# Routing of an attention and mixture-of-experts kernel, moved batch by batch into the attention loop

**Profiler page.** The page is one execution under the profiler, slowest core; times in us unless marked ns, Lnnn a source line. Parts: engine busy times, 40 slices in busy tenths (PEclk is TensorE's granted clock), DMA queues, the critical chain, the costliest instruction groups (busy, mean ns, idle before and its releaser), DMA issues.

```text
span 726.3 us, 13212 instructions
## 1 busy us (share of the span) xinstructions
PE 642.8 (89%) x4134; PEld 393.7 (54%) x4134; DVE 439.5 (61%) x1165; ACT 288.3 (40%) x483; POOL 342.1 (47%) x455
## 2 busy tenths in 40 slices
PE   8998999999999999998797799947999999999930
PEld 5585344444444444453234677834777777777720
DVE  3498888867887688865345676213555555555515
ACT  2413456645655466645763311101222222222215
POOL 6594223322323233322241477771665666666644
PEclk9999999999999999998797899977999999999975
DMA  6576525250807100060000134462666676666658
GB/s 225 135 176 135 160 79 139 99 167 1 250 15 199 24 5 1 22 146 19 0 3 1 62 109 170 168 220 72 104 112 107 107 116 109 107 111 106 106 106 285
DMA packets 53042, 77.64 MB, mean 107 GB/s; under 512 B 6187, under 2 KB 47827, under 8 KB 52059
## 3 DMA queue, kind: packets, MB, share of 16 engines
q1 hardware_dynamic: 37699, 56.08, 27.4%
q0 software_dynamic: 14448, 19.31, 16.2%
q10 hardware_dynamic: 832, 1.44, 0.6%
HBM read 42.68 MB, written 33.74 MB: 105 GB/s over the span
## 4 chain that ended last, share of the span: by engine, by line
PE 66%; DVE 13%; POOL 9%; issue 5%; DMA 4%; ACT 1%; SPq 1%; ACTq 0%; DVEq 0%; POOLq 0%
PE S2P L1077 13%; PE PVP L833 11%; PE S1P L803 9%; PE S1P L1090 9%; POOL expert_rows L539 9%; PE S2P L824 8%; DVE NM L1180 6%; PE S1P L806 3%; PE S2P L1022 2%; PE MIS L909 2%; PE MIS L933 2%; DMA acc<-ATT,QS 2%; DMA XT<-in_xT 1%; PE MIS L1069 1%; PE PVP L1069 1%
## 5 line engine op out<-in xcount | busy, mean ns | idle before, releaser
L1180 DVE TENSOR_REDUCE NM<-S1P 128x1 f32<-128x384 f32 (+2 forms) x352 | 203.2, 600 | 69.9 <-PE S1P L806 63.2
L640 ACT ACTIVATE ATT<-S2P 128x1024 f32<-128x1024 f32 (+1 forms) x192 | 163.5, 881 | 74.1 <-PE S2P L824 71.5
L551 POOL DMA_INDIRECT acc<-ATT,QS x79 | 123.0, 1557 | 88.8 <-DVE ATT L1445 72.9
L528 POOL COPY VC<-VA 128x8 f32<-128x8 f32 x128 | 24.5, 192 | 233.1 <-ACT ATT L640 232.8
L803 PE MATMUL S1P<-KS,QS 72*128 72x256 bf16 (+1 forms) x472 | 122.3, 302 | 5.5 <-DVE NM L1180 4.9
L824 PE MATMUL S2P<-QS,KS 75*128 75x512 bf16 (+1 forms) x352 | 102.4, 370 | 8.0 <-ACT ATT L640 7.9
L1077 PE MATMUL S2P<-W,ATT 128*128 x316 | 108.7, 467 | 0.4 <-DVE ATT L1430 0.4
L833 PE MATMUL PVP<-ATT,VC 128*32 128x512 f32 (+3 forms) x1024 | 98.5, 463 | 0.0
L803 PEld LDWEIGHTS S1P<-KS,QS 72*128 72x128 bf16 x472 | 42.1, 97 | 90.4 <-DVE NM L1180 67.2
L694 ACT ACTIVATE ATT<-S2P 128x176 f32<-128x176 f32 x79 | 25.0, 317 | 153.8 <-PE S2P L1077 153.8
L806 PE MATMUL S1P<-MQ,IDB 128*128 128x128 bf16 (+1 forms) x352 | 83.9, 238 | 0.0
(11 more groups left out here) (219 smaller groups left out, 793.8 us busy)
## 6 DMA issues: line engine op xcount, KB each, us to landing
QS<-expert_rows SPq DMA_DIRECT2D x79, 136.5 KB, 2.5
QS<-q_parts SPq DMA_DIRECT2D x21, 384.0 KB
W<-in_w SPq DMA_DIRECT2D x2, 3168.0 KB, 12.8
W<-acc SPq DMA_DIRECT2D x16, 256.0 KB, 5.6
q_parts<-W SPq DMA_DIRECT2D x12, 256.0 KB, 5.8
QS<-in_w SPq DMA_DIRECT2D x1, 2816.0 KB
expert_rows<-PADX SPq DMA_DIRECT2D x17, 136.5 KB, 2.6
k_parts<-W SPq DMA_DIRECT2D x24, 96.0 KB, 7.0
```

Of the source, the lines that this page charges most:

```text
L551: nc.gpsimd.indirect_dma_start(acc[n % 2], bass.IndirectOffsetOnAxis(XS[n % BUFS][:, D:D + 1].bitcast(U32), 0), YS[n % 4], None, compute_o ...
L640: nc.scalar.activation(dst, src, ACT.Exp, scale=SCALE).then_inc(exp_done, 1)
L1180: nc.vector.tensor_reduce(NM[:, q, s % G * GH + h0:s % G * GH + h0 + nh], banks[i % len(banks)][:, 0:nh * w].rearrange("p (h k) -> p h k", ...
```

**Starting point.**

| what | value |
|---|---|
| time, median of 3 runs | 729.95 us (729.36 to 731.36) |
| the profiled execution's own time | 728.02 us |
| its span | 726.3 us |
| PE busy | 642.8 us (89%) |
| DVE busy | 439.5 us (61%) |
| ACT busy | 288.3 us (40%) |
| POOL busy | 342.1 us (47%) |

**Reference program.**

```python
scores = jnp.einsum('bhqd,bhkd->bhqk', q, k)
scores = jnp.where(causal, -jnp.inf, scores)
attn = jax.nn.softmax(scores / jnp.sqrt(jnp.float32(HD)), axis=-1)
ctx = jnp.einsum('bhqk,bhkd->bhqd', attn, v)
...
x = _layernorm(x + attention)                  # over the last axis
...
scores = jax.nn.sigmoid(xt @ gate_w.T)         # per token, 16 experts
group_scores = scores.reshape(T, 4, 4).max(axis=-1)
_, gidx = jax.lax.top_k(group_scores, 2)
_, idx = jax.lax.top_k(masked, 4)
w = scores at idx; w = w / w.sum(axis=-1, keepdims=True)
...
g = jax.nn.silu(h1) * h3 * combine[:, :, None]
y = jnp.einsum('tei,edi->td', g, W2)
z = jax.nn.silu(xt @ Ws1.T) * (xt @ Ws3.T) @ Ws2.T
x = _layernorm(x + y + z)
```

**Patch.** The 16 token tiles are routed in five portions: batches 0, 1 and 2, and the last batch in two halves. Statistics, normalisation, transposes, logits, choice of experts and places of a batch are put into the loop, one small VectorE instruction behind each reduction of a score tile (`beside`), those of batch 2 and of the first half of batch 3 into groups 26 to 31. The square root becomes a logarithm and an exponential, with one Newton step on GpSimd. From group 21 on GpSimd sends token rows inside the loop, two in a group and then one, 16 in all; the other 48 come behind the loop. In the last six groups VectorE instead of ScalarE evicts PVP. The shared expert's output is stored batch by batch. The diff, cut to its core; `choose`, `weigh` and `place_step` have the instructions of `choose`, `weigh` and `place` before, picked by a number k.

```diff
+LAST = NB - 1
+ROUTES = tuple((QT * r, QT) for r in range(LAST)) + ((QT * LAST, 2), (QT * LAST + 2, 2))
+HALF, TAIL = LAST, LAST + 1
+PAIR_AT = {12: 0, 13: 1, 20: 2, 21: 3}
+LOGITS_AT = {13: 0, 21: 1}
+PLACES_AT = {19: 0, 27: 1}
...
+def rows_sent(s):
+    return 2 * min(5, max(0, s - 21)) + max(0, s - 26)
...
+            def shared_out(b):
+                sp.wait_ge(sh_yused, QT * (b + 1))
+                sp.dma_start(acc[0][b * T:(b + 1) * T, :].rearrange("(t p) d -> p t d", p=P),
+                             SHO[:, QT * b:QT * (b + 1), :]).then_inc(res_out, 16)
...
+            for b in range(LAST):
+                shared_out(b)
...
+            for n in range(4):
+                rows_load(n)
+            shared_out(LAST)
...
+            def send_row(i):
+                t, j = divmod(i, TOPK)
+                pool.wait_ge(pu_ready, t // QT + 1 + t // (NT - 2))
+                nc.gpsimd.indirect_dma_start(xs_d, bass.IndirectOffsetOnAxis(PU[:, t, j:j + 1], 0),
+                                             X1E[:, t, :], None).then_inc(rows_in, 16)
...
+            def deviation(r):
+                pool.wait_ge(std_ready, r + 1)
+                ts = slice(RT[r].t0, RT[r].t0 + RT[r].n)
+                nc.gpsimd.tensor_scalar(SD[:, ts], MV[:, ts, 1], EPS, -0.5, ALU.add, ALU.mult).then_inc(newton, 1)
+                nc.gpsimd.tensor_tensor(SHIFT[:, ts], RSTD[:, ts], RSTD[:, ts], ALU.mult).then_inc(newton, 1)
+                pool.wait_ge(newton, 4 * r + 2)
+                nc.gpsimd.tensor_tensor(SHIFT[:, ts], SHIFT[:, ts], SD[:, ts], ALU.mult).then_inc(newton, 1)
+                pool.wait_ge(newton, 4 * r + 3)
+                nc.gpsimd.tensor_scalar(SHIFT[:, ts], SHIFT[:, ts], 1.5, None, ALU.add).then_inc(newton, 1)
+                pool.wait_ge(newton, 4 * r + 4)
+                nc.gpsimd.tensor_tensor(RSTD[:, ts], RSTD[:, ts], SHIFT[:, ts], ALU.mult).then_inc(rstd_ready, 1)
...
+                    if b and g == 2 and kt == 3 or s == NB * G - 3 and kt == 2:
+                        deviation(b - 1 if g == 2 else HALF)
+                    i = rows_sent(s) + kt // 2
+                    if kt % 2 and i < rows_sent(s + 1):
+                        send_row(i)
+            deviation(TAIL)
+            for i in range(rows_sent(NB * G), TJ):
+                send_row(i)
...
+            def rough(r):
+                act.wait_ge(var_ready, r + 1)
+                ts = slice(RT[r].t0, RT[r].t0 + RT[r].n)
+                nc.scalar.activation(SD[:, ts], MV[:, ts, 1], ACT.Ln, bias=EPSC[:, 0:1]).then_inc(act_step, 1)
+                act.wait_ge(act_step, r + 1)
+                nc.scalar.activation(RSTD[:, ts], SD[:, ts], ACT.Exp, scale=-0.5).then_inc(std_ready, 1)
...
-                    if k == 3 and s == NB * G - 5:
-                        act.wait_ge(var_ready, NB - 1)
-                        nc.scalar.activation(SD[:, 0:4 * NB - 4], MV[:, 0:4 * NB - 4, 1], ACT.Sqrt,
-                                             bias=EPSC[:, 0:1]).then_inc(std_ready, 1)
-                        nc.scalar.preload_act_table(ACT.Exp)
-                    if k == 3 and s == NB * G - 1:
-                        scores(0, S1P[1])
+                    if k == 4 and s in PAIR_AT:
+                        copy_pair(PAIR_AT[s], MIS)
+                    if k == 2 and b and g == 2:
+                        rough(b - 1)
+                    if k == 4 and s == NB * G - 4:
+                        scores(2, S1P[1])
+                    if k == 2 and s == NB * G - 3:
+                        rough(HALF)
+                    if k == 4 and last:
+                        scores(HALF, S1P[0])
                 if not last:
                     exps(s + 1, 0)
-                act.wait_ge(pv_done, s * 4 + 8)
-                act.wait_ge(ctxT_ready, s + 1)
-                nc.scalar.activation(PVS[:, :], PVP[:, :], ACT.Copy).then_inc(pvs_ready, 1)
...
+                    if s in PLACES_AT:
+                        pe.wait_ge(norm_done, s + 1)
+                        places(PLACES_AT[s], MIS)
...
+                    if s == NB * G - 5:
+                        transpose_pair(4)
+                    if s == NB * G - 4:
+                        logits(2, S1P[1])
+                    if s == NB * G - 2:
+                        places(2, S1P[1])
+                        transpose_pair(6)
+                    if s == NB * G - 1:
+                        logits(HALF, S1P[0])
                     pv(s, 0)
-                    if max_half is not None:
-                        maxima(max_half, s)
+                    if s == NB * G - 5:
+                        transpose_pair(5)
+                    if s == NB * G - 4:
+                        oproj(LAST, 0, S1P[0])
+                        oproj(LAST, 1, S1P[0])
                     s2_tile(s, 5)
                     ahead(0)
                     pv(s, 1)
-                    if NB * G - 4 <= s < NB * G - 1:
-                        pair(2 * (s - NB * G + 4))
+                    if max_half is not None:
+                        maxima(max_half, s)
                     pv(s, 2)
-                    if NB * G - 4 <= s < NB * G - 1:
-                        pair(2 * (s - NB * G + 4) + 1)
...
+                    if s in LOGITS_AT:
+                        logits(LOGITS_AT[s], MIS)
...
+                if s in LOGITS_AT:
+                    pe.wait_ge(score_ready, LOGITS_AT[s] + 1)
+                elif s in PAIR_AT:
+                    pe.wait_ge(x1T_copied, PAIR_AT[s] + 1)
+                if s in PLACES_AT:
+                    pe.wait_ge(pu_ready, PLACES_AT[s] + 1)
...
-                if s == NB * G - 1:
-                    pe.wait_ge(x1T_copied, PAIRS_A)
-                    logits(0, TA, S1P[1])
                 group(s)
-            places(0, TGP[1][:, 0:TA * E])
-            pe.wait_ge(score_ready, 1)
-            for piece in range(4):
-                oproj(NB - 1, piece, S1P[piece // 2])
-            pe.wait_ge(oproj_used, 2 * NB)
+            pe.wait_ge(pu_ready, LAST)
+            for piece in range(2, 4):
+                oproj(LAST, piece, S1P[1])
...
+            places(HALF, TGP[1])
+            units(0, 2)
+            transpose_pair(NT // 2 - 1)
+            units(2, 4)
+            logits(TAIL, MIS)
+            units(4, 7)
+            places(TAIL, MIS, QT * E)
...
+                    beside(s, i - s1_before(s))
+                if s == NB * G - 6:
+                    for k in range(17, 21):
+                        choose(1, k)
+                    for k in range(4):
+                        weigh(1, k)
+                    normalise(2)
+                if s == NB * G - 5:
+                    place(1, MIS)
+                    copy_pair(4)
+                    copy_pair(5)
+                if s == NB * G - 4:
+                    residual(LAST, 0, S1P[0])
+                    for k in range(5):
+                        statistics(HALF, k)
+                if s == NB * G - 3:
+                    for k in range(21):
+                        choose(2, k)
+                    for k in range(4):
+                        weigh(2, k)
+                if s == NB * G - 2:
+                    place(2, S1P[1])
+                    normalise(HALF)
+                    copy_pair(6)
+                if s >= S1_LAST:
+                    dve.wait_ge(pv_done, s * 4 + 8)
+                    dve.wait_ge(ctxT_ready, s + 1)
+                    nc.vector.tensor_copy(PVS[:, :], PVP[:, :]).then_inc(pvs_ready, 1)
...
+            def choose(r, k):
...
+            def beside(s, i):
+                b, g = divmod(s, G)
+                if b and g == 0 and i in (5, 9):
+                    residual(b - 1, int(i == 9), MIS)
+                if b and g == 1 and i <= 8:
+                    statistics(b - 1, i)
+                if b in (1, 2) and g == 3 and i in (1, 3, 5, 6):
+                    normal_row(b - 1, (1, 3, 5, 6).index(i))
+                if b in (1, 2) and g == 3 and i == 7:
+                    normalised()
+                if b in (1, 2) and g == 6 and 4 <= i < 8:
+                    choose(b - 1, i - 4)
+                if b in (1, 2) and g == 7 and i < 11:
+                    choose(b - 1, i + 4)
+                if b in (2, 3) and g == 0 and i in (2, 7):
+                    choose(b - 2, (2, 7).index(i) + 15)
+                if s == 18 and 3 <= i < 7:
+                    choose(0, i + 14)
+                if s == 18 and 7 <= i < 11:
+                    weigh(0, i - 7)
+                if s == 19 and 7 <= i < 11:
+                    place_step(0, i - 7, MIS)
...
+            for k in range(9):
+                choose(HALF, k)
+            residual(LAST, 1, S1P[1])
+            for k in range(5):
+                statistics(TAIL, k)
+            for k in range(9, 17):
+                choose(HALF, k)
+            for k in range(4):
+                weigh(HALF, k)
+            normalise(TAIL)
...
+            units(0, 1)
+            place(HALF, TGP[1])
+            units(1, 4)
```

(146 more changed lines are left out.)

200 lines of the change are left out of this document (74 added, 126 removed).

**Predicted.** GpSimd's scatter of token rows was taken to bound the kernel behind the loop. With the loop's end about unchanged, the first expert tile would come 26 us earlier: 729.95 - 26 = 704 us, 693 to 715 in 8 of 10 cases.

**Outcome.** The edit saved 1.5% of the run time.

The change takes the kernel from 730.01 us to 718.48 us (median of 4 runs, 716.78 to 722.26); the ratio is 0.9847, 95% interval 0.9801 to 0.9893. It is 11.5 us faster, where 26 us had been forecast, and 718.48 lies above the forecast range.

A forecast was written before the change was run, and what follows sets the result against it.

The forecast's parts named there:

- what bounds the kernel behind the loop: Behind the loop: GpSimd's scatter of token rows bounds; TensorE stands still from 480 until the first expert tile at 495.89.
- The 48 transfers left behind the loop: GpSimd behind the loop: 48 transfers at 1.30 us take 62 us, from near 402 to 464.
- what the routing costs in the groups with score tiles: In the loop: transposes, logits and places add 7 us for matmuls and 5 for waits on small dependent steps.
- The feared case: 24 groups with routing each 1.35 us longer: 32 us lost against 26 gained, 736 us; slower at all given 0.04.
- what is removed at the loop's end: Loop's last groups: a stall of some 6 us (square root, statistics) and logits of 5.81 us go.
- the loop ends about where it did: End of the loop: near 391, where its last work had ended near 390, despite the interleaved routing.
- the balance of +12 and -12 us: Loop: 7 us matmuls and 5 us waits added, against a 6 us stall and 5.81 us logits removed.
- The mis-sized term: In the loop: 5 us added for waits on small dependent steps of the interleaved routing.
- the rest of the sum: Behind the loop: shared expert starts near 397, scatter near 402, first expert tile moves from 495.89 to about 470.
- The expert tiles, said to be unchanged: From the first expert tile at 495.89 to the end at 726.3: 230 us that the change leaves as they are.

**Why the prediction was wrong in size and right in direction.**

**What decided the outcome.** The kernel got 11.5 us faster, 718.48 instead of 730.01 us, because 16 of the 64 transfers of token rows, 1.26 us each on GpSimd, moved from behind the attention loop into it, where they cost almost nothing (from the end of the loop's first group to its last transposes it took 326.9 us with them and 326.3 without). With all 64 behind the loop and the rest of the change in place the kernel took 738.64 us: the hidden transfers are worth 20.2 us, and everything else together costs 8.6 us against the kernel before, at 730.0. That second number holds what the forecast missed: the loop ends later. 26 us had been forecast for the whole.

**Right: what bounds the kernel behind the loop.** It was said that the scatter sets the start of the expert tiles and that TensorE stands still from 480 to 496 us. So it was: that stretch is gone, the shared expert now ends last, and the first expert tile follows 0.4 us later. One time was misread: 495.89 us, taken for the first expert tile, is the second's, and the first started at 494.67. The 48 transfers left behind the loop were put at 62 us; they took 62.2 (420.1 to 482.3).

**Near: what the routing costs in the groups with score tiles.** The loop has 32 groups, 0 to 31; the last six, 26 to 31, have no score tiles for the row maxima. 7 us of matmuls and 5 of waits were added for routing in all of the loop, neither of them worked out from a row; groups 8 to 25 alone grew by 10.2 us, which leaves 1.8 for the rest. TensorE's busy time in them grew from 176.3 to 184.7 us, so it is mostly TensorE's own added work, part of it at a lower clock (0.94 from 200 to 230 us). The feared case, 32 us more by small VectorE steps that hold back score tiles and by the falling clock of a stalling TensorE, did not come there: 11 of the 18 groups are within 0.3 us of their old length, and three (13, 19 and 21) carry 6.6 of the 10.2 us. What it named, stalls and a falling clock, came in the last groups.

**Near: what is removed at the loop's end.** A stall of some 6 us, where the square root and the statistics stood, and the gate's logits of 12 tiles, 5.81 us, were taken off, 12 us. Groups 26 and 27 together fell by 4.4 us and group 31 by 6.3, 10.7 in all. The 4.4 are a balance: the old stall went, but TensorE is idle for 4.5 us in group 26 by a new one, so that the number came near is partly luck.

**Wrong: "the loop ends about where it did".** The loop's last transposes came at 412.54 instead of 395.40 us, 17.1 later, 4.1 of them in that profile's unchanged start, so 13.0 us by the change. The step that failed is the balance of +12 and -12 us: what was added came to 23.8 us and not 12, 10.2 in groups 8 to 25 and 13.6 in groups 28 to 30, which grew from 22.52 to 36.08 us. Groups 28 to 30 have no score tiles for the row maxima, so TensorE has nothing to fill the time with while VectorE and GpSimd work through their small dependent routing steps.

The mis-sized term is that of the waits. An estimate from busy and idle times, with the busy time of a group that ran at a low clock set against that of the same group at full clock (group 28: 12.60 and 9.36 us; group 30: 9.72 and, unread matmuls left out, 6.58; groups 13 and 14: 22.4 and 21.1), divides the 23.8 us into some 8 us of matmuls, for which 7 had been forecast, and some 8 us of waits and 8 of lower clock, for which 5 had been forecast together. Two things were missed.

- The clock. TensorE was busy 6.95 of 11.45 us in group 26 and 6.39 of 10.50 in group 29, and its granted clock behind them was 0.71 to 0.74 and 0.60, a mix of its two levels, 2.4 and 1.2 GHz. With 15 matmuls that nobody reads put into those idle stretches and one in group 30, the clock of groups 27 and 28 was 1.00 and that of group 30 0.85, these three groups took 6.9 us less, and the kernel took 710.85 us, 7.6 less, although it did more. Group 28 alone took 12.99 us at 0.74 and 9.74 at 1.00. The Trainium skill, "TensorE: Matmul & The Clock Gate", section "What's actually happening", says that the clock is released or held back by how busy the engine has been recently; by that rule filling the idle time should give time back, and these runs agree.
- The eviction. The change lets VectorE instead of ScalarE evict the product with the values in the last six groups. In VectorE's program the eviction stands behind the normalisation of batch 2 in group 26 and behind the choice in group 29, and TensorE stood idle for it, for 2.79 and 1.59 us. With ScalarE evicting again the kernel took 712.26 us, 6.2 less; group 26 fell by 2.9 us and group 29 by 1.6, and the clock in groups 27 and 28, behind it, rose to 1.00 and 0.85, so that the two causes overlap. ScalarE's eviction with 6 of the 15 unread matmuls, those in groups 29 and 30, gave 708.52 us.

What gained nothing by itself: leaving out 17 of the 21 VectorE instructions of batch 2's choice gave 718.93 us, and putting group 30's transposes behind its first product gave 719.89, both as long as the change itself within its spread (716.78 to 722.26). In both profiles group 30 ran at a clock of 0.57 or less, so these two runs do not tell what the choice or the place of the wait would cost at full clock.

**Open.** With ScalarE's eviction and the 6 unread matmuls groups 28 to 30 still take 30.35 us against 22.52 before. TensorE is busy for 26.75 us in them, 3.1 of that with the unread matmuls, against 21.4 before; so of the 7.8 us some 5.5 are waits, unread matmuls included, and 2.3 busy time, 1.5 of which is group 28 at a clock of 0.85. Which of the waits could be taken away no run showed.

**Then the rest of the sum.** The shared expert was said to start near 397 us and started at 415.8, 3.2 us behind the loop's last transposes; the scatter was said to start near 402 and started at 420.1; the first expert tile, said to come near 470, came at 489.8. All three are late by 18 to 20 us, and 17.1 of that is the later end of the loop. The other 1 to 3 us have smaller causes: the forecast took 390 for the end of the loop before, where the last transposes came at 395.40, so its 397 left 1.6 us between them and the shared expert; and from there to the first expert tile it took 74.0 us, where 73 had been put. The expert tiles, said to be unchanged, took 3.2 us less, counted from the first tile's start at 494.67 and 489.77: in the first 70 us TensorE's granted clock was 0.97 before, when it came out of 15.15 idle microseconds, and 1.00 after; that this explains all of it is not shown.

**What to carry to other kernels.**

When work of other engines is interleaved into a loop, price each group by what TensorE has left to do in it: here routing cost 10.2 us in 18 groups with score tiles for the row maxima and 13.6 us in three groups that had none. An idle stretch of TensorE can be charged twice, once itself and once by the lower clock of the matmuls behind it; a few matmuls that nobody reads are a cheap test of that, and took 7.6 us off here. An eviction that TensorE waits for should not stand behind a long chain in one engine's program, even if that engine is less busy: with ScalarE evicting, VectorE was busy for 24.5 us in the last six groups and ScalarE for 33.5, and that was the faster kernel.

**What the runs showed of the hardware that was not expected.**

- TensorE's clock fell after quite short gaps: in group 26, with waits of 0.20, 0.41, 0.95 and 2.79 us, the next two groups ran at 0.71 and 0.74; behind group 29, with none over 1.59 us, the four transposes that open group 30 took 1.11 us instead of 0.66, and the group ran at 0.60.
- The same gap does not always bring the clock down. The same group 28, unedited, ran at 0.74 in three profiles (12.99 or 13.00 us) and at 1.00 in another (9.74 us). Group 20, behind the same wait of 1.56 us, took 9.37 us at 1.00 in two profiles and 10.92 to 11.01 us at 0.84 or 0.85 in five, without any edit up to there.
- ScalarE evicts PVP (128x512, float32) in 597 ns, VectorE in 692, so the move to VectorE is slower by 0.1 us each time besides the queueing.
- A transfer of 128 token rows takes GpSimd 0.96 us and 0.30 us to the next, 1.26 us in a row; sent singly between the masks of the attention loop it hardly lengthened the groups (groups 28 to 30: 36.1 us with such transfers, 35.5 us without).
